# Expert tiles spread over more steps, a batch's first delta projection two steps later, and one gather per step

## The diff under test

- Expert tiles stand at steps 13 to 69 at distances of 3 to 5; before, at 13 to 56 at distances of 1 to 4. Output tiles, gathers and the silu of the gathered rows move with them.
- The ring of `yd` (the gated y, transposed back, which `O` reads) holds 20 units and not 16. Room for it comes from `xg` (an expert tile's tokens) and `ebr` (its bias), which have one buffer each and not two; their loads are issued later, and the bias has a semaphore of its own.
- The first pair of batches 1 to 3 has its delta chain later: `D` 6 steps ahead of the pair's first step and not 8, with `DX`, `DE`, `DP` and `DW` 5, 4, 4 and 4 steps ahead and not 7, 6, 6 and 5. `DM` stays 3 ahead. `XN`, whose result `D` reads, stands 6 steps ahead (batch 1) and 7 steps ahead (batches 2 and 3), as before.
- Each gather has a step of its own; before, a batch's two stood in one step, and those of the last two batches, four in all, in step 100.

```diff
--- before.py
+++ after.py
@@ -47,7 +47,7 @@
 BP = JT // 2
 
 
-R_STATE, R_U, R_DELTA, R_YD = 6, 12, 4, 16
+R_STATE, R_U, R_DELTA, R_YD = 6, 12, 4, 20
 POOLED = 1
 PRODUCT_AHEAD = 3
 B_LOAD_AT = (27, 27, 29, 30)
@@ -94,13 +94,15 @@
 G_AT = ((3, 4), (6, 8, 11, 19), (1, 4, 10, 18), (4, 6, 13, 17))
 X_AT = (0, 23, 22, 22)
 SILU_AT = (6, 23, 21, 21)
-E_AT = (13, 15, 18, 21, 25, 27, 30, 31, 34, 39, 42, 45, 48, 52, 56)
-O_AT = ((60, 65, 74, 75), (84, 87, 90, 101), (107, 113, 119, 121))
-GATHER_AT, SILU_ROWS_AT = (58, 79, 100), (62, 85, 105)
+E_AT = (13, 16, 20, 24, 28, 32, 36, 40, 44, 48, 53, 57, 61, 65, 69)
+O_AT = ((74, 77, 81, 85), (91, 95, 99, 103), (108, 112, 116, 120))
+GATHER_AT = ((71, 72), (88, 89), (101, 102), (103, 104))
+SILU_ROWS_AT = (75, 92, 106)
 LAST_O_AT = (116, 125)
 
 AFTER = dict(TA=1, UA=2, UC=2, GA=1, XA=1, EV=1, BA=1, OM=2,
              XS=1, XM=1, XR=2, XP=2, XN=3)
+BEFORE_FIRST = dict(D=6, DX=5, DE=4, DP=4, DW=4, DM=3)
 BEFORE = dict(D=8, DX=7, DE=6, DP=6, DW=5, DM=3)
 XT_BEFORE, Y_AFTER, B_AFTER = 2, 1, 2
 ROUTE_AT = (3, 3, 4, 4)
@@ -134,7 +136,7 @@
     for p in range(PAIRS):
         base = 2 * CH * p
         if p:
-            for stage, steps in BEFORE.items():
+            for stage, steps in (BEFORE if p % BP else BEFORE_FIRST).items():
                 put(base - steps, stage, p)
         if p < PAIRS - 1:
             put(base + 2 * CH + SUM + B_AFTER, "B", p)
@@ -166,10 +168,10 @@
         put(q - XT_BEFORE + AFTER["XA"], "XA", k)
         put(q, "E", k)
         put(q + AFTER["EV"], "EV", k)
+    for b, steps in enumerate(GATHER_AT):
+        for tt, q in enumerate(steps):
+            put(q, "FG", b, tt)
     for b, steps in enumerate(O_AT):
-        put(GATHER_AT[b], "FG", b)
-        if b == 2:
-            put(GATHER_AT[b], "FG", 3)
         put(SILU_ROWS_AT[b], "SF", b)
         for n, q in enumerate(steps):
             put(q, "O", b, n // 2, n % 2)
@@ -279,9 +281,9 @@
         gt = sb("gt", [P, 2, TB, CHAN])
         ygt = sb("ygt", [P, 2, TB, P])
         yd = sb("yd", [P, R_YD, STEPS])
-        xg = sb("xg", [P, 2, HID])
+        xg = sb("xg", [P, HID])
         xgt = sb("xgt", [P, KT, P])
-        ebr = sb("ebr", [P, 2, HID])
+        ebr = sb("ebr", [P, HID])
         yr = sb("yr", [P, HID])
         fg = sb("fg", [P, TB, HID])
         xr = sb("xr", [P, TB, HID])
@@ -318,8 +320,9 @@
             "l_cst", "l_ch", "l_rw", "l_lnw", "l_wx", "l_wdt", "l_gw", "l_wg", "l_wo"))
         l_b = [sem(f"l_b{c}") for c in range(CH)]
         l_c = [sem(f"l_c{c}") for c in range(CH)]
-        l_xg = [sem(f"l_xg{s}") for s in range(2)]
+        l_xg = sem("l_xg")
         l_e = [sem(f"l_e{s}") for s in range(2)]
+        l_eb = sem("l_eb")
         l_xr = [sem(f"l_xr{t}") for t in range(TB)]
         l_fg = [sem(f"l_fg{t}") for t in range(TT)]
 
@@ -410,9 +413,9 @@
             def load_expert_tokens(k):
                 if k == 0:
                     sp.wait_ge(s_scat, 16 * TT)
-                if k >= 2:
-                    sp.wait_ge(filled["XT"], k - 1)
-                sp.dma_start(xg[:, k % 2, :], xs[k * P:(k + 1) * P, :]).then_inc(l_xg[k % 2], 16)
+                if k:
+                    sp.wait_ge(filled["XT"], k)
+                sp.dma_start(xg[:, :], xs[k * P:(k + 1) * P, :]).then_inc(l_xg, 16)
 
             def load_expert_weights(k):
                 s = k % 2
@@ -424,7 +427,12 @@
                     sp.wait_ge(freed["E"], k - 1)
                 e = sp.value_load(ek[0:1, k:k + 1], min_val=0, max_val=EXPERTS - 1)
                 sp.dma_start(ew[:, s, :, :], exp_w[bass.ds(e, 1), :, :, :].rearrange("o p k h -> (o p) k h")).then_inc(l_e[s], 16)
-                sp.dma_start(ebr[:, s, :], exp_b[bass.ds(e, 1), :].broadcast_to([P, HID])).then_inc(l_e[s], 16)
+
+            def load_expert_bias(k):
+                if k:
+                    sp.wait_ge(freed["E"], k)
+                e = sp.value_load(ek[0:1, k:k + 1], min_val=0, max_val=EXPERTS - 1)
+                sp.dma_start(ebr[:, :], exp_b[bass.ds(e, 1), :].broadcast_to([P, HID])).then_inc(l_eb, 16)
 
             def store_expert_tile(k):
                 sp.wait_ge(freed["E"], k + 1)
@@ -456,12 +464,17 @@
                     if t == ("SC", TT - 1):
                         sp.wait_ge(routed, 1)
                         for k in range(2):
-                            load_expert_tokens(k)
+                            if k == 0:
+                                load_expert_tokens(k)
                             load_expert_weights(k)
-                    if t[0] == "XA" and t[1] + 2 < ETILES:
-                        load_expert_tokens(t[1] + 2)
+                            if k == 0:
+                                load_expert_bias(0)
+                    if t[0] == "XA" and t[1] + 1 < ETILES:
+                        load_expert_tokens(t[1] + 1)
                     if t[0] == "EV":
                         store_expert_tile(t[1])
+                        if t[1] + 1 < ETILES:
+                            load_expert_bias(t[1] + 1)
                         if t[1] + 2 < ETILES:
                             load_expert_weights(t[1] + 2)
                         if t[1] == ETILES - 1:
@@ -561,18 +574,17 @@
                                                 xn[:, t[1], :], None).then_inc(s_scat, 16)
                     if t[0] == "FG":
 
-                        b = t[1]
+                        _, b, tt = t
                         if b == 0:
                             pool.wait_ge(s_ys, 16 * ETILES)
                         if b == 1:
-                            pool.wait_ge(out_done, TB * b)
+                            pool.wait_ge(out_done, tt + 1)
                         if b == 2:
                             pool.wait_ge(y_taken, JT * (b + 1))
-                        for tt in range(TB):
-                            tile = TB * b + tt
-                            pool.indirect_dma_start(rows_of(b, tt), None, ys,
-                                                    bass.IndirectOffsetOnAxis(ap=slot[:, tile:tile + 1], axis=0)
-                                                    ).then_inc(l_fg[tile], 16)
+                        tile = TB * b + tt
+                        pool.indirect_dma_start(rows_of(b, tt), None, ys,
+                                                bass.IndirectOffsetOnAxis(ap=slot[:, tile:tile + 1], axis=0)
+                                                ).then_inc(l_fg[tile], 16)
                     if t[0] == "OA":
                         _, b, tt = t
                         pool.wait_ge(freed["O"], 2 * (TB * b + tt + 1))
@@ -718,7 +730,7 @@
                     if t[0] == "BA":
                         p = t[1]
                         if 2 * p >= R_YD:
-                            act.wait_ge(filled["O"], 2 * TB * (p // BP - 1))
+                            act.wait_ge(filled["O"], 2 * TB * ((2 * p + 1 - R_YD) // JT + 1))
                         nc.scalar.activation(pair(yd, p, R_YD), m[:, 0:2 * STEPS], ACT.Copy).then_inc(freed["B"], 1)
                     if t[0] == "BE":
                         act.wait_ge(filled["BL"], t[1] + 1)
@@ -988,7 +1000,8 @@
                     if t[0] == "EV":
                         if n:
                             dve.wait_ge(s_ys, 16 * n)
-                        nc.vector.tensor_tensor(yr[:, :], m[:, 0:HID], ebr[:, n % 2, :],
+                        dve.wait_ge(l_eb, 16 * (n + 1))
+                        nc.vector.tensor_tensor(yr[:, :], m[:, 0:HID], ebr[:, :],
                                                 ALU.add).then_inc(freed["E"], 1)
                     if t[0] == "OM":
 
@@ -1133,12 +1146,12 @@
                         mm(m[:, 0:NE], cst[:, C_TRI:C_TRI + P], oneh[:, :], True, True)
                         last = mm(m[:, NE:2 * NE], cst[:, C_ONE:C_ONE + P], oneh[:, :], True, True)
                     if t[0] == "XT":
-                        pe.wait_ge(l_xg[n % 2], 16 * (n // 2 + 1))
+                        pe.wait_ge(l_xg, 16 * (n + 1))
                         for k in range(KT):
-                            last = flip(m[:, k * P:(k + 1) * P], xg[:, n % 2, k * P:(k + 1) * P])
+                            last = flip(m[:, k * P:(k + 1) * P], xg[:, k * P:(k + 1) * P])
                     if t[0] == "E":
                         pe.wait_ge(freed["XT"], n + 1)
-                        pe.wait_ge(l_e[n % 2], 32 * (n // 2 + 1))
+                        pe.wait_ge(l_e[n % 2], 16 * (n // 2 + 1))
                         for k in range(KT):
                             last = mm(m[:, 0:HID], xgt[:, k, :], ew[:, n % 2, k, :], k == 0, k == KT - 1)
                     if t[0] == "B":
```

## The program it belongs to

```python
xn = layernorm(x)                                  # x: 4 batches x 256 steps x 512
# state-space layer
u, gate = split(xn @ W_in.T)                       # 1024 channels each
u = silu(causal_conv4(u) + conv_b)
dt, B, C = split(u @ Wx.T, [32, 16, 16]); each one: rmsnorm
delta = softplus(dt @ Wdt.T + dt_bias)
state = exp(delta * A) * state + delta * u * B     # per channel: 16 states, step after step
y = sum_states(state * C) + u * D;  y = y * silu(gate)
s = y @ W_out.T
# experts: each token goes to the one of 8 experts with the largest logit
g = silu(xn @ expert_w[sel].T + expert_b[sel]),  sel = argmax(xn @ gate_w.T + gate_b)
out = x + s * g
```

## Baseline

| | before |
|---|---|
| median of 3 runs | 567.64 us (566.0 to 568.18) |
| the profiled execution: time, span | 566.43 us, 564.6 us |
| granted TensorE clock, mean | 0.902 |
| busy: PE, DVE, ACT, POOL | 81%, 87%, 64%, 78% |
| scan (L816, x128), mean of one | 2275 ns |
| product on VectorE (L805, x97), mean of one | 1196 ns |
| states times C on GpSimd (L510, x128), mean of one | 2357 ns |
| weights of an expert (x15), from issue to landing | 5.1 us |

### Its profile

The page is one execution under the profiler, slowest core; times in us unless marked ns, Lnnn a source line. Parts: engine busy times, 40 slices in busy tenths (PEclk is TensorE's granted clock), DMA queues, the critical chain, the costliest instruction groups (busy, mean ns, idle before and its releaser), DMA issues. The chain is left out here.

```text
span 564.6 us, 7033 instructions
## 1 busy us (share of the span) xinstructions
PE 457.1 (81%) x2192; PEld 333.6 (59%) x2192; DVE 489.0 (87%) x466; ACT 362.1 (64%) x798; POOL 440.4 (78%) x229
## 2 busy tenths in 40 slices
PE   6889998989949799998988588888684665776884
PEld 5646865655726467665656475766564564664752
DVE  4776799899975988999989899998899997799982
ACT  2453729767947645877886776776957765876540
POOL 2025629999955729899967999999679999999991
PEclk9986698989988989999987799999998695878999
DMA  8538302455423983254207610011004412000011
GB/s 283 218 120 348 114 0 75 173 205 219 147 98 115 375 321 121 75 205 154 91 19 254 214 39 19 1 56 39 1 21 148 151 42 73 16 2 19 2 56 38
DMA packets 21333, 65.86 MB, mean 117 GB/s; under 512 B 2768, under 2 KB 3024, under 8 KB 19120
## 3 DMA queue, kind: packets, MB, share of 16 engines
q1 hardware_dynamic: 18192, 56.50, 28.2%
q0 software_dynamic: 2256, 8.13, 4.0%
q10 hardware_dynamic: 848, 0.79, 0.4%
HBM read 53.22 MB, written 12.19 MB: 116 GB/s over the span
## 5 line engine op out<-in xcount | busy, mean ns | idle before, releaser
L510 POOL TENSOR_TENSOR st<-st,cb 128x1024 f32<-128x1024 f32 x128 | 299.7, 2357 | 66.9 <-DVE st L816 54.7
L816 DVE TENSOR_TENSOR_SCAN st<-dA,st 128x1024 f32<-128x1024 f32 x128 | 290.1, 2275 | 17.7 <-ACT dA L612 13.3
L612 ACT ACTIVATE dA<-dl,ch 128x255 f32<-128x255 f32 x512 | 212.6, 465 | 38.3 <-DVE st L816 37.2
L1018 PE MATMUL yp<-cst,st 128*128 128x128 f32 x1024 | 145.6, 299 | 17.8 <-POOL st L510 17.8
L1018 PEld LDWEIGHTS yp<-cst,st 128*128 128x128 f32 x1024 | 131.4, 156 | 30.2 <-POOL st L510 23.0
L805 DVE TENSOR_TENSOR st<-wp,bb 128x1024 f32<-128x1024 f32 x97 | 116.0, 1196 | 3.4 <-issue 3.1
L501 POOL TENSOR_TENSOR st<-wsb,bb 128x1024 f32<-128x1024 f32 x31 | 73.1, 2358 | 4.7 <-PE yp L1018 4.7
L1015 PE MATMUL mp<-wg,xnt 128*128 128x512 f32 x128 | 64.2, 649 | 5.3 <-DVE ur L840 2.5
L1015 PE MATMUL mp<-shared,yd 128*128 128x256 f32 (+1 forms) x224 | 60.3, 421 | 7.3 <-ACT yd L722 3.5
L1015 PE MATMUL mp<-shared,xgt 128*128 128x512 f32 x120 | 56.6, 617 | 4.6 <-DMA ebr<-in_exp_b 3.8
L1015 PE MATMUL mp<-xnt,wu 128*128 128x256 f32 x224 | 54.1, 399 | 1.1 <-ACT dl L757 1.1
(11 more groups left out here) (121 smaller groups left out, 414.0 us busy)
## 6 DMA issues: line engine op xcount, KB each, us to landing
shared<-in_exp_w SPq DMA_DIRECT2D x15, 1024.0 KB, 5.1
cb<-bc_by_state SPq DMA_DIRECT2D x16, 512.0 KB, 5.7
bb<-bc_by_state SPq DMA_DIRECT2D x15, 512.0 KB, 4.7
tokens_by_expert<-xr POOLq DMA_DIRECT2D x1, 3840.0 KB, 13.1
xg<-tokens_by_expert SPq DMA_DIRECT2D x15, 256.0 KB, 5.2
ebr<-in_exp_b SPq DMA_DIRECT2D x15, 256.0 KB, 6.4
expert_rows<-yr SPq DMA_DIRECT2D x15, 256.0 KB, 2.1
shared<-in_x SPq DMA_DIRECT2D x8, 256.0 KB, 8.1
```

The lines of the kernel that those rows point to most:

```text
L510: nc.gpsimd.tensor_tensor(st[:, q % R_STATE, :], st[:, q % R_STATE, :], cb[:, c * CW:(c + 1) * CW], ALU.mult).then_inc(cm_done, 1)
L612: last = nc.scalar.activation(dA[q % 2][:, n * STEPS + 1:(n + 1) * STEPS], dl[:, i % R_DELTA, 1:STEPS], ACT.Exp, scale=ch[:, j, at:at + 1])
L816: nc.vector.tensor_tensor_scan(st[:, q % R_STATE, :], dA[q % 2][:, :], st[:, q % R_STATE, :], 0.0, ALU.mult, ALU.add).then_inc(scan_done, 1)
L1018: return nc.tensor.matmul(o, src, ident, is_transpose=True, start=start, stop=stop, skip_group_check=True)
```

## Timing with the edit

Run time went up by 1.6%.

The changed kernel takes 576.21 us (median; 575.23 to 578.83), and the kernel before took 567.91 us beside it. The ratio is 1.0159 with a 95% interval of 1.0118 to 1.0200, so the change makes the kernel slower. The prediction was a gain.

A forecast was written before the change was run, and what follows sets the result against it. The prediction took VectorE to set the pace in the middle, GpSimd close behind, and counted VectorE's idle time: 6.5 + 3 + 2 + 2.5 - 1 = 13 us, from 567.6 to about 554.6 us; it predicted 554.5 us, between 547 and 563.

The forecast's parts named there:

- The sum: Whole kernel: VectorE's idle time to be won, 6.5 + 3 + 2 + 2.5 - 1 = 13 us.
- The hole at the first change of batch: From 160 us, VectorE loses 8.5 of 20 us; with the delta projection two steps later, 6.5 us come back.
- that way to a slower kernel: Each batch's first product waits some 3 us at all three changes; output tiles crowd GpSimd: 571 us; chance of slower 0.09.
- Even distances of the expert tiles: From 190 to 220 us, waits lose 5.65 us; expert tiles at even distances should return 3 us.
- Later changes of batch: Changes of batch after the first lose less than it does; 2 us expected back there.
- One gather per step: Four gathers in one step hold GpSimd and VectorE waits 4.17 us; one per step returns 2.5 us.
- a GpSimd without slack as a way to a slower kernel: Late stretch: later output tiles crowd a GpSimd without slack, part of the 571 us case; chance of slower 0.09.
- The late stretch and the shortened chain: Two steps less before the next batch's first product, and output tiles piling up late: 1 us charged together.
- Single buffers for tokens and biases: Expert tiles' single buffers cost nothing, since 3 to 5 steps lie between tiles.

## Afterwards

### Why the prediction was wrong

The kernel got slower by 1.6% (576.2 us against 567.9 us) because tasks that the change moved landed where they hold up queues that run in order. Two such places carry the loss. Expert tiles put at steps 20 and 24 stand among the next batch's projections and norms in TensorE's queue, and one put at step 57 stands for a PSUM bank (where TensorE's results go) that the norms still hold: with these three tiles moved off their steps the ratio to the kernel before fell from 1.0159 to 1.0055. And one output tile, moved to step 95, puts its store between the loads of C for the last batch in SyncE's queue: with that store alone issued behind the loads, the ratio fell to 1.0092. With both edits the kernel took 564.1 us beside 566.4 us before (0.9955), so the two places account for more than the whole loss; and between the kernel with the tiles moved (569.6 us) and that with both edits only the store differs, 5.5 us.

The sum failed in a second way, which these repairs don't mend. Even with both the kernel is 0.45% faster, 2.3 us by the medians, where 13 us were forecast: waits that end at one step were counted as time won at the end.

Point by point:

- **The hole at the first change of batch, 6.5 us.** The mechanism was right, and the size larger at the spot: 9.2 us between the scans of steps 26 and 27, of which 8.4 us are VectorE's idle time. But a gain at one spot is not a gain at the end. In the kernel before with the later delta projection alone, 9.0 us at step 27 were 1.9 us at the last scan, and the median was 0.3% lower (564.1 us beside 565.6 us, ratio 0.9967, interval 0.9938 to 0.9996). It lost 2.4 us at the next change of batch, where the first product waited 2.79 us for the shortened chain: the prediction had charged 1 us for this and for the late stretch together. In the changed kernel itself that way to a slower kernel did not come: around its changes of batch no such product waits longer than 0.8 us.
- **Even distances of the expert tiles return 3 us from step 27 to 37** (before, the distances were 1 to 5 steps and not 1 to 4). They returned about half: of the 2.7 us won there 1.6 us are waits that ended and 1.1 us VectorE's work that now stands elsewhere, and at step 38 a new wait of 2.67 us came. The step that failed: the sum credits the new places with a gain and puts at nothing what a tile holds up in its new step. At step 20 a tile stands ahead of a projection in TensorE's queue and in the same PSUM bank. Its 3.60 us delay the projection, which started 0.35 us after TensorE was free for it, once VectorE had taken the tile; VectorE waited 6.5 us in four pieces up to step 26, and against the kernel before steps 21 to 26 lost 5.9 us. At step 57 the tile needs the bank that holds the sums of the rms norms. The change took the delta projection out of the way of the norms, and put an expert tile in its place: TensorE stood 3.99 us for the last instruction of the norms, and VectorE then waited 3.10 us for the tile. With the three tiles moved, steps 21 to 26 lost nothing.
- **Later changes of batch return 2 us.** They returned nothing: at the second, step 59 lost 3.5 us by that tile and by step 63 the kernel was hardly further ahead than at step 53 (4.8 and 4.5 us), and at step 98, in the third, GpSimd stood 5.21 us.
- **One gather per step returns 2.5 us.** It returned nothing that can be told. VectorE's wait of 4.17 us was read as time to be won, though the prediction itself named a GpSimd without slack as a way to a slower kernel. From step 98 to its last product GpSimd was busy 100.2 of 101 us after and 100.6 of 103 us before, with 50 instructions in both. GpSimd sets the end there, and VectorE's waits only show it. With the gathers of the last two batches put back into one step the changed kernel took 577.1 us (ratio 1.0187, interval 1.0120 to 1.0254), no gain and no loss that can be told.
- **The late stretch and the shortened chain cost 1 us.** This term was mis-sized. The prediction looked for crowding on GpSimd, and the cost came through SyncE's queue: a store that waits for GpSimd's addition held two loads of C behind it, GpSimd stood 5.21 us, and as it had hardly any slack from there on, the product with C of step 98 was 7.7 us late where that of step 97 was 2.0 us late, and the last was 7.3 us late. And the output tiles pile up on TensorE: from 79 to 85 it was busy 30.9 of 32.8 us, with 166 matmuls where the kernel before has 125, and 4.9 us were lost there.
- **Single buffers for tokens and biases cost nothing.** At the distances of the change no wait for a bias shows. With tiles only two steps apart VectorE did wait 1.55 us for one.

Left open: what the 4.9 us from 79 to 85 are worth in the time. With two output tiles moved away TensorE had 125 matmuls there again, but 2.5 us were lost at step 89, the profiled execution ran 8 matmuls there at the lower clock (6.70 us and not 3.70 us), and the median of 572.9 us beside 565.6 us (ratio 1.0151, interval 1.0065 to 1.0237) tells no difference. The 3.4 us at steps 38 and 39 were not tried. The trace shows a wait of 2.67 us there: VectorE's product needs a copy by ScalarE, which stood 8.34 us for a projection that TensorE started late, behind the expert tile of step 36 and after 1.63 us of standing for a PSUM bank. Nor do the runs part the bank from the queue at steps 20 and 24, where TensorE stood only 0.35 us for the bank.

The stand at step 57 fits what the Trainium skill says of the queues (PSUM — Partial Sum Buffer, "Engine vs sequencer instructions"): matmuls start and complete in program order. The trace agrees: the delta projection behind the standing tile had all that it needed and started only at 300.86 us, when the tile was through.

### What to carry to other kernels

Before a task is moved in a timetable, look at what stands in the new step on every queue that runs in order: which work it stands ahead of (a tile of 3.60 us ahead of a projection here), which PSUM bank it inherits and who frees it (3.99 us of standing), and what its store or load is queued ahead of (5.21 us for one store ahead of two loads). Count gains only on the engine that sets the pace of the stretch; an idle time of another engine, such as VectorE's 4.17 us beside a GpSimd that was busy 100.6 of 103 us, was not won here. A gain in the middle must be followed to the end of the trace: 9.0 us at step 27 were 1.9 us at the last scan.

### What the hardware showed unexpectedly

A stand of TensorE, a time in which its next instruction waits, can cost more than its length. These are the stretches around the tile of step 57 in the changed kernel (the engines' busy times, then the granted clock, DMA share and GB/s):

```profile
282.00:288.00 6.00, 6.00 (x37) 4.04 (x35) 6.00 (x6) 4.88 (x13) 3.56 (x3) 1.00 0.51 122
288.00:294.20 6.20, 2.28 (x20) 2.04 (x20) 6.10 (x9) 4.47 (x11) 4.71 (x3) 0.94 0.43 178
294.20:301.00 6.80, 6.73 (x9) 2.67 (x10) 3.70 (x5) 2.10 (x5) 4.44 (x2) 0.56 0.02 5
301.00:306.00 5.00, 4.84 (x38) 4.21 (x38) 5.00 (x4) 3.69 (x9) 2.22 (x2) 1.00 0.60 133
```

TensorE was busy 2.28 of 6.2 us, and the clock that it was granted fell from 1.00 to 0.56, mostly the lower of its two levels (1.2 of 2.4 GHz), just as the tile came: its 8 matmuls took 6.65 us and not 3.60 us. So a stand of 3.99 us was followed by another 3.05 us of loss on TensorE. The Trainium skill (TensorE: Matmul & The Clock Gate, "Part 1: The HAM clock gate") calls the throttled state the default, which activity releases; the trace agrees, with 1.00 again in the 5 us behind the tile.

Not every stand does this. Here is one projection, in the kernel before and in the kernel before with the later delta projection alone:

```profile
384.08 3.70 PE L1015 MATMUL mp<-wg,xnt 128*128 128x512 f32 x8 [2.47 <-DVE ur L840]
380.38 6.47 PE L1016 MATMUL mp<-wg,xnt 128*128 128x512 f32 x8 [2.46 <-DVE ur L841]
```

After equal stands it took 3.70 us in one execution, at a granted clock of 1.00, and 6.47 us in the other, at 0.57 while it ran. Such a difference between two traces is no work of the change.
